# First feed-forward of a language-model tower: 64-row expert blocks, a spline run by tile pairs, and slots computed ahead of the list of blocks

### What is the reference?

```python
tile_sigs = jnp.sign(Wd.mean(axis=1))
cluster_sigs = jnp.sign(tile_sigs.reshape(C, TPC, D).mean(1))
in_sigs = jnp.sign(xf)
best_c = jnp.argmax(in_sigs @ cluster_sigs.T, axis=-1)
...
tidx = best_c * TPC + local_best                 # the expert of each token
h = jnp.einsum('nd,nhd->nh', xf, Wd[tidx])
hn = jax.nn.sigmoid(h)
idx = jnp.clip((hn * GRID).astype(jnp.int32), 0, GRID - 1)
base = jnp.take_along_axis(spline_bases[tidx], idx[..., None], axis=-1)[..., 0]
slope = jnp.take_along_axis(spline_slopes[tidx], idx[..., None], axis=-1)[..., 0]
hs = base + slope * (hn * GRID - idx)
y = jnp.einsum('nh,ndh->nd', hs, Wu[tidx]) * scale[tidx][:, None]
return x + y.reshape(B, S, D)
```

### What does the change do?

- `embed` loads the spline tables and splits them there, on ScalarE and VectorE; only the weights of the first attention are loaded ahead of it, all others in that attention.
- `normalise` takes mean and variance from `bn_stats` and `bn_aggr` on VectorE in place of a sum and of squares on ScalarE; ScalarE applies them to half of the tiles.
- `route` counts ahead of ranking, does part of its sums during the matmuls, and computes the blocks' list of experts after the slots. The scatter starts as soon as the slots are there.
- `expert_product` takes blocks of 64 rows: 12 steps of 8 blocks, 8 steps fixed and 4 for overflow. All 12 loads are issued at once.
- `spline` runs the gather, the sigmoid, the table lookup and the scatter by pairs of tiles in one block; ScalarE makes half of the distances. The second weights are loaded there.
- The last gather, the scaling and the addition are done inside the next norm, group by group.
- In the recurrence of the third layer (`gru_steps`), GpSimd splits the inputs of a step one step after it has copied them.

```diff
@@ embed @@
+            start_weight_loads(nc, t, sp, EARLY, t.early_in)
+            t.early_count = t.arrived_count
+            tables_sync(sp)
...
+            tables_vector(dve)
+            for g in range(4):
+                dve.wait_ge(rows_in[g], 16 * 4)
+                hb = t.h[:, 4 * g:4 * g + 4]
+                link(nc.vector.tensor_tensor(hb, hb, bcast(inside[:, 4 * g:4 * g + 4], D), ALU.mult))
+        @block.scalar
+        def _(act):
+            tables_scalar(act)
...
@@ normalise @@
+                for j in range(EACH * g, EACH * g + EACH):
+                    last = v.bn_stats(stats[:, j], src[:, j])
+                last.then_inc(measured, 1)
+                dve.wait_ge(measured, g + 1)
+                for j in range(EACH * g, EACH * g + EACH):
+                    last = v.bn_aggr(mv[:, j], stats[:, j])
+                last.then_inc(var_ready, 1)
             for g in range(GROUPS):
+                if g < BY_ACT:
+                    if gain is None and onto is None:
+                        continue
+                    dve.wait_ge(applied, g + 1)
+                else:
...
+            if fetch is not None:
+                fetch(pool, 0)
             for g in range(GROUPS):
+                if fetch is not None and g + 1 < GROUPS:
+                    fetch(pool, g + 1)
                 pool.wait_ge(var_ready, g + 1)
+                nc.gpsimd.tensor_scalar(group(rstd, g), group(mv, g)[:, :, 1], EPS, None, ALU.add).then_inc(rooted, 1)
+                pool.wait_ge(rooted, g + 1)
+                nc.gpsimd.tensor_tensor(group(rstd, g), group(rstd, g), t.neghalf[:, 0:EACH], ALU.pow).then_inc(rstd_ready, 1)
+                if g < BY_ACT:
+                    pool.wait_ge(rstd_ready, g + 1)
+                    nc.gpsimd.tensor_tensor(group(shift, g), group(mv, g)[:, :, 0], group(rstd, g), ALU.mult).then_inc(moved, 1)
+                    pool.wait_ge(moved, g + 1)
+                    nc.gpsimd.tensor_scalar(group(shift, g), group(shift, g), -1.0, None, ALU.mult).then_inc(shifted, 1)
...
+            for g in range(BY_ACT):
+                act.wait_ge(shifted, g + 1)
                 for j in range(EACH * g, EACH * g + EACH):
-                    last = nc.scalar.activation(square[:, j], src[:, j], ACT.Square, bias=negmean[:, j:j + 1],
-                                                accum_out=power[:, j:j + 1])
-                last.then_inc(squared, 1)
+                    last = nc.scalar.activation(dst[:, j], src[:, j], ACT.Identity, bias=shift[:, j:j + 1], scale=rstd[:, j:j + 1])
+                last.then_inc(applied, 1)
...
@@ attention0, its SyncE program @@
+            start_weight_loads(nc, t, sp, [n for n in t.views if n not in EARLY], t.weights_in)
             start_routed_loads(nc, t, sp)
+            sp.wait_ge(t.weights_in, t.arrived_count)
...
@@ route @@
+            def pick_sum(k, table, into):
+                link(v.tensor_tensor(tmp[:], picks[k][:], rep(table[:], NT), ALU.mult))
+                link(v.tensor_reduce(into[k][:], tmp[:], X, ALU.add))
+            def find_slots(k):
+                for i in range(2):
+                    last = v.tensor_tensor(tmp[:, 8 * i:8 * i + 8], picks[k][:, 8 * i:8 * i + 8], ps[i][:], ALU.mult)
+                link(last)
+                link(v.tensor_reduce(rank[:], tmp[:], X, ALU.add))
+                link(v.scalar_tensor_tensor(out=late[:], in0=rank[:], scalar=float(rows), in1=more[k][:], op0=ALU.is_ge, op1=ALU.mult))
+                link(v.tensor_tensor(rank[:], rank[:], first[k][:], ALU.add))
+                link(v.tensor_tensor(rank[:], rank[:], late[:], ALU.add))
+                v.tensor_copy(t.slot[k][:], rank[:]).then_inc(slot_ready, 1)
+                dve.wait_ge(slot_ready, k + 1)
...
+            link(v.tensor_scalar(own[:], t.iota64[:], float(rows), None, ALU.mult))
+            pick_sum(0, own, first)
+            dve.wait_ge(counted, 1)
...
+            link(v.tensor_tensor(base[:], base[:], own[:], ALU.subtract))
+            pick_sum(0, base, more)
+            dve.wait_ge(ranked, 1)
+            find_slots(0)
+            for k in range(1, K):
+                pick_sum(k, own, first)
+                pick_sum(k, base, more)
+                find_slots(k)
+            link(v.tensor_tensor(cmp[:], ovend[0:1].unsqueeze(1).broadcast_to([1, OVER, E]),
+                                 t.iota64[0:1, 0:OVER].unsqueeze(2).broadcast_to([1, OVER, E]), ALU.is_le))
+            link(v.tensor_reduce(ids[:, E:E + OVER], cmp[:], X, ALU.add))
+            link(v.tensor_scalar(ids[:, E:E + OVER], ids[:, E:E + OVER], float(E - 1), None, ALU.min))
             link(v.tensor_copy(ids[:, 0:E], t.iota64[0:1]))
             link(v.tensor_copy(t.block_expert[:], ids[:]))
+HALF_ROWS = 64
+GROUPS0 = (E + OVER) * HALF_ROWS // P
+STEPS0 = GROUPS0 // BB
...
@@ expert_product @@
             sp.wait_ge(scattered, 16 * NT)
+            for s in range(STEPS0):
+                sp.dma_start(xb[:, s], rows_in[s]).then_inc(loaded[s], 16)
...
+            def multiply(s):
+                pe.wait_ge(xT_ready, s + 1)
+                if s >= 2:
+                    pe.wait_ge(y_ready, s - 1)
+                for n in range(PER):
+                    k, half = n // 2, n % 2
+                    r = HALF_ROWS * half
+                    x = xbT[:, s % 2, k * P + r:k * P + r + HALF_ROWS]
+                    if s < OWN:
+                        last = nc.tensor.matmul(prod[s % 2][r:r + HALF_ROWS, k * D:k * D + D], x, weights[:, PER * s + n], start=True, stop=True)
+                    else:
+                        w = weights[:, bass.ds(late[PER * (s - OWN) + n], 1)].rearrange("p o d -> p (o d)")
+                        last = nc.tensor.matmul(plate[2 * (s % 2) + n // 4][0:HALF_ROWS, D * (n % 4):D * (n % 4) + D], x, w, start=True, stop=True)
                 last.then_inc(multiplied, 1)
+            late = []
+            for m in range(0, OVER, 8):
+                late += list(nc.values_load_multi_w_load_instructions(t.block_expert[0:1, E + m:E + m + 8], engines=[mybir.EngineType.PE],
+                                                                      min_val=0, max_val=E - 1)[1])
             if weights_there is not None:
                 pe.wait_ge(weights_there, 16)
...
@@ split_tables (now called in embed) @@
+    def scalar(act):
+        s = nc.scalar
+        act.wait_ge(tables_in, 16)
+        s.activation(t.tables_2[0:E], full[:], ACT.Copy).then_inc(opened, 1)
+        act.wait_ge(closed, 1)
+        s.activation(t.tables_2[E:P], full[:], ACT.Copy).then_inc(opened, 1)
+        s.activation(t.tables_1[0:E], full[:], ACT.Copy).then_inc(opened, 1)
+        act.wait_ge(closed, 2)
+        s.activation(t.tables_1[0:E], full[:], ACT.Copy).then_inc(opened, 1)
+        act.wait_ge(opened, 4)
...
@@ spline @@
+            sp.dma_start(t.tile_weights[:], t.inp["Wu_T"].rearrange("e h d -> h e d")).then_inc(up_in, 16)
...
+            def sigmoids(pair):
+                act.wait_ge(gathered[pair], 32)
+                nc.scalar.activation(raw[:, 2 * pair:2 * pair + 2], raw[:, 2 * pair:2 * pair + 2], ACT.Sigmoid).then_inc(u_ready, 1)
+            def masks(n):
+                slot = n % SLOTS
+                if n >= SLOTS:
+                    act.wait_ge(used, n - SLOTS + 1)
+                for c in range(DIRECT, G):
+                    nc.scalar.activation(reached[:, slot, c], raw[:, n], ACT.Relu, bias=below[:, c:c + 1])
+                act.wait_ge(distances_ready, n + 1)
+                nc.scalar.activation(reached[:, slot, 1:DIRECT], reached[:, slot, 1:DIRECT], ACT.Relu).then_inc(masks_ready, 1)
...
+            def prepare(pair):
+                if pair == 0:
+                    pool.wait_ge(pickT_ready, 8)
+                pool.wait_ge(u_ready, pair + 1)
                 for u in range(2):
+                    n = 2 * pair + u
+                    slot = n % SLOTS
+                    if n >= SLOTS:
+                        pool.wait_ge(used, n - SLOTS + 1)
+                    g.tensor_copy(pick_now[:, slot], pickT[:, n * P:n * P + P]).then_inc(now_ready, 1)
+                    g.tensor_tensor(reached[:, slot, 1:DIRECT], raw[:, n:n + 1].broadcast_to([P, DIRECT - 1, D]),
+                                    bcast(short[:, 1:DIRECT], D), ALU.subtract).then_inc(distances_ready, 1)
+                if pair >= 2:
+                    pool.wait_ge(gap_ready, pair - 1)
+                g.tensor_scalar(whole[:, pair % 2], raw[:, 2 * pair:2 * pair + 2], float(G), None, ALU.mult).then_inc(floored, 1)
+                pool.wait_ge(floored, pair + 1)
+                g.tensor_scalar(near[:, pair % 2], whole[:, pair % 2], float(G - 1), None, ALU.min).then_inc(near_ready, 1)
+            def scatter(pair):
+                for n in (2 * pair, 2 * pair + 1):
                     pool.wait_ge(used, n + 1)
+                    scatter_tile(nc, t, out, n, scattered)
```

(127 more changed lines are left out.)

387 lines of the change are left out of this document (153 added, 234 removed).

### What does the profiler show before the change?

How to read it: one execution, slowest core, us unless ns; L and a number is a source line. 1 busy time by engine, 2 the same in 40 slices (tenths; PEclk the granted TensorE clock), 3 DMA queues, 4 the chain that set the end, 5 groups by cost and what they waited for, 6 DMA issues and landing times. The chain is left out here.

```text
span 2121.6 us, 61904 instructions
## 1 busy us (share of the span) xinstructions
PE 1376.7 (65%) x22870; PEld 1111.6 (52%) x22870; DVE 1167.4 (55%) x3646; ACT 659.8 (31%) x2564; POOL 756.2 (36%) x1544
## 2 busy tenths in 40 slices
PE   0899412357333731299947986888888888888452
PEld 0566302312322421199944663777777777777331
DVE  1455674169316657277765774555555555555663
ACT  1555401134112330044434653222222222222331
POOL 4333304346231020545533553333333333333210
PEclk9999756779665855599977897555555555555565
DMA  6800004400540003189920000000000000000001
GB/s 109 323 2 1 1 12 117 129 1 0 192 125 1 0 8 150 53 260 319 333 73 1 1 2 1 1 0 0 0 0 0 0 0 0 0 0 0 0 0 40
DMA packets 116462, 119.57 MB, mean 56 GB/s; under 512 B 31245, under 2 KB 93266, under 8 KB 116322
## 3 DMA queue, kind: packets, MB, share of 16 engines
q1 hardware_dynamic: 88610, 98.64, 14.7%
q10 hardware_dynamic: 21120, 10.49, 1.6%
q0 software_dynamic: 6656, 9.55, 1.5%
HBM read 87.93 MB, written 34.87 MB: 58 GB/s over the span
## 5 line engine op out<-in xcount | busy, mean ns | idle before, releaser
L2292 POOL COPY r_states<-gs_h 128x16 f32 x256 | 54.3, 212 | 362.7 <-DVE gs_h L2268 362.7
L2283 POOL TENSOR_TENSOR gs_now<-gs_now 128x48 f32<-128x48 f32 x518 | 139.8, 270 | 41.2
L2200 PE MATMUL gs_r<-gs_h,r_wh 128*128 128x8 bf16 x2048 | 98.3, 174 | 84.2 <-DVE gs_h L2268 84.2
L2261 DVE TENSOR_TENSOR gs_rh<-gs_r,gs_h 128x16 f32<-128x16 f32 x256 | 63.1, 246 | 150.6 <-ACT gs_r L2228 150.6
L2268 DVE TENSOR_TENSOR_SCAN gs_h<-gs_weigh,gs_feed 128x48 f32<-128x48 f32 x256 | 65.9, 257 | 126.7 <-ACT gs_feed L2233 126.7
L2228 ACT ACTIVATE gs_r<-gs_r 128x16 f32<-128x16 f32 x256 | 46.8, 183 | 277.1 <-PE gs_r L2200 277.1
L2200 PEld LDWEIGHTS gs_r<-gs_h,r_wh 128*128 128x128 f16 x2048 | 75.4, 105 | 107.4 <-DVE gs_h L2268 107.4
L1518 POOL DMA_INDIRECT expert_rows<-e_yb,e_xb x96 | 95.7, 997 | 94.4 <-DVE e_yb L1653 91.8
L2200 PE MATMUL gs_c<-gs_rleft,r_wh 128*128 128x8 bf16 x3072 | 118.0, 168 | 0.0
L2200 PE MATMUL gs_r<-gs_hleft,r_wh 128*128 128x8 bf16 x3072 | 118.0, 168 | 0.0
L2200 PE MATMUL gs_z<-gs_hleft,r_wh 128*128 128x8 bf16 x3072 | 117.8, 168 | 0.0
(11 more groups left out here) (537 smaller groups left out, 3804.4 us busy)
## 6 DMA issues: line engine op xcount, KB each, us to landing
f_w<-in_experts_W_dram SPq DMA_DIRECT2D x96, 512.0 KB, 4.9
ex_xb<-sorted_in SPq DMA_DIRECT2D x40, 256.0 KB, 4.6
sorted_out<-ex_yb ACTq DMA_DIRECT2D x40, 256.0 KB, 4.9
tagged_in<-blank SPq DMA_DIRECT2D x12, 528.0 KB, 8.3
e_xb<-tagged_in SPq DMA_DIRECT2D x96, 66.0 KB, 4.6
sorted_in<-zeros SPq DMA_DIRECT2D x12, 512.0 KB, 7.4
f_rows<-expert_rows SPq DMA_DIRECT2D x8, 256.0 KB, 5.2
expert_rows<-e_yb,e_xb POOLq DMA_INDIRECT x96, 4.8
```

Source lines behind the costliest of these rows:

```text
L2200: last = nc.tensor.matmul(bank[g][i][:, m * B:m * B + B], t.wh_parts[wpart][:, g, k, m * P:m * P + P], parts[hpart][:, k * B:k * B + B], s ...
L2261: v.tensor_tensor(rh[:, i], r[:, i], now_h, ALU.mult).then_inc(rp_ready[0], 1)
L2283: g.tensor_tensor(now[k][:, slot].rearrange("p g w -> p (g w)"), full, full.bitcast(BF16)[:, 1:6 * W:2], ALU.subtract).then_inc(np_ready[k ...
L2292: g.tensor_copy(states[:, :, :, bass.ds(n, 1)].rearrange("p k b o -> p (k b o)"), h[:, (u + 1) % RH, :, 2]).then_inc(copied, 1)
```

### How fast was the old version?

| what | value |
|---|---|
| median of 3 runs | 2118.71 us (2117.16 to 2119.12) |
| profiled execution, its own time | 2123.34 us |
| its span | 2121.6 us |
| PE busy / weight load busy | 65% / 52% of the span |
| VectorE / ScalarE / GpSimd busy | 55% / 31% / 36% |
| mean granted TensorE clock | 0.695 of full speed |

### What was predicted before the run?

The first feed-forward was taken as a chain where nearly every engine waits for one. Savings of 5 + 24 + 31 + 48 + 14 + 10 = 132 us, less a few us of allowed loss, gave 1990 us, range 1965 to 2020.

### Faster or slower?

Run time went down by 5.5%.

The changed kernel takes 2000.95 us, the median of four runs (1998.79 to 2001.19), against 2118.04 us before in the same comparison: ratio 0.9445, 95% interval 0.9428 to 0.9461. That is 117 us faster. The profiled execution after spans 1999.4 us.

The account below looks back on a forecast made before the run.

Parts of the forecast that it names:

- the norms: New mean and variance computation in the norms: forecast to save about nothing.
- first copy: Spline: from the first gather to the first predicated copy, 51.4 us before, 14 us expected by pairs.
- Embedding: Embedding stage: weights no longer loaded there were to end it about 5 us sooner.
- Routing and first scatter: First feed-forward: reordered routing starts the scatter 13 us earlier; table split moved into the embedding saves another 11 us.
- Products: Last scatter to first gather, 53.0 and 49.7 us before: 36 us each with 12 steps of 2.2 us, 31 us saved.
- Pairs of the spline: Spline: eight pairs at about 12 us each instead of 11; first gather to last scatter 161 to about 113 us, 48 saved.
- Last gather into the norm: Last gather overlapping the next norm: 14 us saved.
- Second feed-forward: Second feed-forward: its scatter also starts earlier, 10 us saved.
- Recurrence: Third layer's 256 steps: strongest risk; moved split delaying the copy of states, 0.6 us a step, would give about 2140 us.

### Why was the prediction right, and where single steps of it missed?

**The outcome.** The kernel became 117 us faster (2000.95 us, ratio 0.9445). The forecast was 1990 us with a range of 1965 to 2020 us. The profiled executions differ by 122.2 us. No single cause has most of it. The largest is that stages which waited for each other now overlap: the spline's gathers and scatters run beside its tile pairs (31 us), and the last gather runs inside the norm (10.4 us). The others are slots that are ready earlier in both feed-forwards (12.3 and 10.5 us), less time in which GpSimd and VectorE hold each other up (11.2 us in the first scatter, 17.5 us in the recurrence), shorter products (12.3 us) and, within the spline, a shorter preparation less slower pairs (8 us). The remaining 9 us are the embedding with the norms behind it and small parts all over the kernel.

The largest piece is the spline, from the first gather to the last scatter: 161.2 us before, 122.0 us after. With all gathers put ahead of the first pair this stage began its first predicated copy 13.0 us later. With all scatters put behind the last pair, the way from the first gather to the second one took 17.8 us longer. The two add up to 31 us of the 39 us. The rest of that stage is a balance: by the traces the shorter preparation ahead of the first tile pair gives 21.9 us (51.4 us from gather to first copy before, 29.5 us with all gathers still ahead), and the slower pairs take 14.3 us back (eight pairs in 102.7 us, 88.4 us before). Tried alone were these two overlaps, the order of the routing, the recurrence's split, the register loads and the place of the spline's remainders. The blocks of 64 rows, the move of the tables' split, the last gather inside the norm, the embedding and the new norms were not: their shares are read from the traces.

**Embedding: forecast 5 us, from weights no longer loaded there.** The first norm began 4.3 us earlier, and 3.4 us of that were left at the routing, so the norms and the attention between gave nothing, as forecast. No run shows that the weights are the cause.

**Routing and first scatter: forecast 24 us, measured 23.5 us.** The reordered routing has its slots 11.8 us after it starts, where it took 23.6 us. The forecast was 13 us for this and 11 us for the scatter; 12.3 and 11.2 us came. With only the routing's order put back, the kernel took 2020.05 us against 2000.95 us, and the slots came 11.9 us later in the first feed-forward and 10.8 us later in the second, counted from the start of the routing. The scatter's last issue follows its first start by 21.6 us in place of 32.8 us. In the kernel before, four of GpSimd's 16 indirect DMAs stretched from 1.0 us to between 2.65 and 5.75 us beside VectorE's split of the tables:

```profile
324.87 4.42 DVE L966 TENSOR_TENSOR f_full<-f_full,f_tables 64x4096 f32<-64x4096 f32 x1
329.32 2.29 DVE L967 CAST f_tables<-f_full 64x4096 bf16<-64x4096 f32 x1
...
325.98 5.75 POOL L758 DMA_INDIRECT sorted_in<-f_xf,slot  x1 [0.30 <-issue]
```

It ends at 331.73 us, 0.1 us after the cast. That the split causes this was read from the overlap, not tried alone in this place.

**Products: forecast 31 us for both, measured 12.3 us. This step failed.** A product is the stretch from the last scatter to the first gather. The forecast put it at 36 us; it took 45.2 us. The eight fixed steps were shorter than the 2.2 us forecast, 1.61 us each, the overflow steps a little longer, 2.48 us. But TensorE now loads the 32 numbers of the overflow experts into registers ahead of its first transpose. The first transpose came 12.3 us after the first load was issued. With fixed experts and no register loads it came after 2.8 us, both products fell to about 36 us, the forecast's figure, and the kernel took 1979.14 us. The forecast had counted the removal of the slow register loads at the tail and had not charged such loads, 32 in place of 16, at the head.

**Pairs of the spline: forecast 12 us a pair, measured 12.96 us.** The forecast saw that GpSimd would be busy for most of each pair and allowed for a loss of a few us in all; it did not say which operation would pay. A pair has two new VectorE operations, for the remainder (how far a value lies within its cell of the spline). One of them met a GpSimd subtraction and took 1.8 us in place of 0.42 us. With both moved to a time at which GpSimd generates the descriptors of indirect DMAs, a pair took 11.54 us, less than forecast, and the kernel 1990.19 us. This, with a first copy 16.5 us behind the gather where 14 us were forecast, is what made the stage save 39 us and not 48 us.

**Last gather into the norm: forecast 14 us, measured 10.4 us.** GpSimd serves the gathers and the reciprocal roots of each group in turn, so VectorE waits about 5 us for the third and the fourth group of tiles, as its timeline after shows:

```profile
552.87 1.18 DVE L1241 SCALAR_TENSOR_TENSOR h<-f_hid,f_scale,h 128x128 f32<-128x128 f32 x4 [5.09 <-DMA f_hid<-sorted_out,slot]
...
560.45 1.14 DVE L1241 SCALAR_TENSOR_TENSOR h<-f_hid,f_scale,h 128x128 f32<-128x128 f32 x4 [5.09 <-DMA f_hid<-sorted_out,slot]
```

**Second feed-forward: forecast 10 us, measured 10.5 us.** Its first slots come 11.6 us sooner after the start of its routing, and the first product with the experts' second matrix 10.5 us sooner.

**Recurrence: forecast as a risk of losing, measured 17.5 us gained. This step failed too,** and it is what covered much of the products' miss. The change has GpSimd split the inputs of a step into bf16 parts, by two subtractions, one step after it has copied them. The forecast looked at whether this would make GpSimd's copy of the states late. What mattered was which of its operations lies beside VectorE's product r*h (a gate times the state), which every one of 256 steps waits for. Before, that product averaged 246 ns and met GpSimd's two subtractions; after, it takes 181 ns, since the subtractions run a little earlier. 65 ns times 256 are 16.6 us. With only the split put back behind the copy, the product's mean was 273 ns, the recurrence 651.0 us in place of 627.4 us (92 ns times 256 are 23.6 us), and the kernel took 2022.66 us.

That the sum came so near is thus partly luck, as two misses cancel in part: products, spline and last gather gave 31 us less than forecast, the recurrence 17.5 us that the forecast had only as a risk, and small parts all over the kernel another 5 us. Without the recurrence's gain the time would have been about 2018 us, at the edge of the range; the run with the split put back lies just outside it.

### What carries over to other kernels?

When work is moved from the end of a stage to its start, charge it there: by the trace the 16 register loads made the last four steps of a product slow before (14.5 us, the four steps ahead of them 5.9 us), and at its head, where TensorE has nothing else to do, 32 of them cost 9.5 us. When GpSimd and VectorE both compute, look at which VectorE operation on the path lies beside a GpSimd operation; moving either one by a fraction of a step gave 17.5 us here in the recurrence and would have given 9.9 us in the spline, without removing any work. A wait whose releaser reads "issue" and that ends long after its DMA has landed was here the sign of register loads, which no view shows as work.

### What did the runs show of the hardware that was not expected?

- An operation of VectorE with two SBUF inputs beside a computing GpSimd: 0.42 us alone and 1.79 us beside a subtraction of 128x896 for 128x256 elements; 181 ns and 286 ns (median) for 128x16, beside subtractions of 128x48. Predicated copies with the table in PSUM kept 0.33 to 0.35 us apiece throughout. The Trainium skill, page "SBUF — State Buffer", section "Who interferes with whom", says that a VectorE instruction with two SBUF inputs contends with a GpSimd instruction that reads SBUF. For GpSimd's subtractions these runs agree. A GpSimd copy of 128x48, which reads SBUF too, lay beside the product of 128x16 (1219.08 to 1219.34 us, and 1219.21 to 1219.39 us) and did not lengthen its 181 ns.
- Descriptor generation was held up by a VectorE subtraction too: the indirect DMA of 5.75 us began under it and should have been through in 1.0 us, 2.3 us before the cast behind it began. After the change the first scatter's took 2.45 us beside a comparison of 2.28 us, and 1.11 us where the list of experts, which begins with that comparison, was computed ahead of it. The embedding shows it without any cast on VectorE: one begun under the tables' subtraction ended 0.9 us behind it. Not every such operation does this. In the second feed-forward a VectorE product of 128x1024, with both inputs in SBUF, and an indirect DMA began together, and the DMA took its usual 0.98 us; the rows of these last two cases stand below. The same section infers that a tensor_tensor takes only the read interface, which descriptors do not need. In the first three cases the measurement differs, and it decides; what sets the fourth apart is open.
- 16 matmul instructions of 64 rows whose outputs alternate between the two halves of the partitions took 1.09 us, as long as eight of 128 rows (1.06 us). The same 16 with all outputs in the lower half took 1.96 us. Registers are ruled out, since fixed weights left it at 1.96 us, and so is the clock, granted at 1.00 in both; the placement alone was not tried. The Trainium skill, page "TensorEngine Tiling (Array Packing)", section "Key Properties", says that different tiles of the array can load weights and multiply in parallel, which would make it so; the trace is in keeping with that.
- Reading 32 expert numbers into registers held up TensorE's first transpose of a product by 9.5 us beyond the landing of its rows (12.3 us against 2.8 us from the first load's issue).

Descriptor generation held (first two rows) and free (last two), both in the changed kernel:

```profile
21.59 4.42 DVE L1012 TENSOR_TENSOR tables_full<-tables_full,tables 64x4096 f32<-64x4096 f32 x1 [7.88 <-ACT tables L1019]
22.55 4.34 POOL L285 DMA_INDIRECT h<-in_tables_dram,tok_row  x1 [0.30 <-issue]
...
750.78 1.27 DVE L745 TENSOR_TENSOR rt_tmp<-f_pick,rt_base 128x1024 f32<-128x1024 f32 x1
750.80 0.98 POOL L1566 DMA_INDIRECT tagged_in<-f_rows,slot  x1 [0.31 <-issue]
```
